# Two of four value projections move into the first two chunks of a linear-attention layer

### Which function is being tuned?

```python
q, k, v = xn @ Wq.T, xn @ Wk.T, xn @ Wv.T
phi_q, phi_k = elu(q) + 1, elu(k) + 1            # per head, chunks of 128
A = where(mask, phi_q @ phi_k.T, 0)
num = A @ v + phi_q @ S_prev                     # S: running sum of phi_k.T @ v
den = A.sum(-1) + phi_q @ Z_prev + EPS
attn = (num / den) @ Wp.T + bp
u = xn @ H                                       # Hadamard, 512 x 512
ffn = quantise_4bit(u) @ ternary(weight).T
out = x + attn + ffn
```

### Which lines change?

The value projection of chunk 2 moves from ahead of chunk 0's scores to between chunk 0's scores and its transposes of u. That of chunk 3 moves from behind chunk 0's transposes to the same place in chunk 1. Both write into `ps_o`. ScalarE's copies of both results move to just ahead of the copy of the transposes in their chunk. Waits are changed to fit.

```diff
@@ -169,7 +169,7 @@
         ps_tern = [ps_t[:], ps_p[3]]
         ps_w = [ps_y[0], ps_y[1], ps_o[:], ps_t[:]]
 
-        ps_v, ps_u = [ps_p[2], ps_p[3], ps_y[0], ps_o[:]], [ps_o, ps_p[0], ps_o, ps_t]
+        ps_v, ps_u = [ps_p[2], ps_p[3], ps_o[:], ps_o[:]], [ps_o, ps_p[0], ps_o, ps_t]
 
         def pairs(ps):
 
@@ -529,7 +529,6 @@
                 act.activation(den[:], ps_y[1][:, 0:DEN_COLS], ACT.Identity, bias=eps_scaled[:, 0:1]).then_inc(den_ready, 1)
                 hadamard_odd(2)
                 hadamard_odd(3)
-                values(2)
 
                 def y_high(j):
                     act.wait_ge(y_ready, TILES * i + j + 1)
@@ -537,12 +536,12 @@
                     act.activation(y_hi[:, j % 2, :], y_sb[:, 0, :], ACT.Copy).then_inc(yhi_ready, 1)
 
                 for j in range(TILES):
+                    if j < 2:
+                        values(j + 2)
                     act.wait_ge(qt_full, TILES * i + j + 1)
                     wait(act, ffn_full, TILES * i + j - 1)
                     act.activation(qt[:, j % 2, :], ps_qt, ACT.Copy, bias=-ROUND_LOW).then_inc(qt_ready, 1)
-                    if j == 0:
-                        values(TILES - 1)
-                    else:
+                    if j:
                         y_high(j - 1)
                     act.wait_ge(ffn_full, TILES * i + j + 1)
                     act.wait_ge(u_small, 5 * (TILES * i + j + 1))
@@ -880,9 +879,9 @@
                     if t == 1 and first:
                         pe.wait_ge(ternt_done, KC)
                     elif t == 2:
-                        wait(pe, y_ready, TILES * i)
+                        pe.wait_ge(u_pairs, 2 * (TILES * i + 3))
                     elif t == 3:
-                        pe.wait_ge(u_pairs, 2 * (TILES * i + 3))
+                        pe.wait_ge(ffn_drained, TILES * i + 1)
                     split_product(ps_v[t], [
                         (xt[:, k, cols(t)], wt[:, k, :]) for k in range(KC)
                         for xt, wt in ((xt_hi, wv_hi), (xt_hi, wv_lo), (xt_lo, wv_hi))]).then_inc(v_full, 1)
@@ -914,7 +913,6 @@
                 denominators()
                 hadamard(2)
                 hadamard(3)
-                project_v(2)
 
                 def scores(j):
 
@@ -936,7 +934,6 @@
                     pe.wait_ge(had_done, 1)
                     pe.wait_ge(sdiag_ready, TILES * i + j + 1)
                     if j == 0:
-                        pe.wait_ge(v_ready, TILES * i + 3)
                         pe.wait_ge(den_ready, i + 1)
                     else:
                         pe.wait_ge(y_ready, TILES * i + j)
@@ -976,6 +973,8 @@
                 for j in range(TILES):
                     scores(j)
 
+                    if j < 2:
+                        project_v(j + 2)
                     pe.wait_ge(u_ready, TILES * i + j + 1)
                     pe.wait_ge(s_ready, 5 * i + j + 1)
                     if j:
@@ -983,17 +982,13 @@
                     for k in range(KC):
                         last_t = pe.transpose(ps_qt[:, cols(k)], u_low16[:, j, k * P:(k + 1) * P], ident16[:])
                     last_t.then_inc(qt_full, 1)
-                    if j == 0:
-                        project_v(TILES - 1)
                     if j >= 2:
                         project_out(i, j - 2)
                     carried_values(j)
 
                     key_values(j)
-                    if j == 0:
-                        pe.wait_ge(v_ready, TILES * (i + 1))
-                    elif j == 1:
-                        pe.wait_ge(ffn_drained, TILES * i + 1)
+                    if j < 2:
+                        pe.wait_ge(v_ready, TILES * i + j + 3)
                     else:
                         pe.wait_ge(both_ready, TILES * i + j - 1)
                     for k in range(KC):
```

### Where does the old version spend its time?

The page is one execution under the profiler, slowest core; times in us unless marked ns, Lnnn a source line. Parts: engine busy times, 40 slices in busy tenths (PEclk is TensorE's granted clock), DMA queues, the critical chain, the costliest instruction groups (busy, mean ns, idle before and its releaser), DMA issues.

```text
span 2156.6 us, 64154 instructions
## 1 busy us (share of the span) xinstructions
PE 2066.7 (96%) x25170; PEld 1150.4 (53%) x25170; DVE 1712.8 (79%) x3146; ACT 1077.3 (50%) x1847; POOL 1306.6 (61%) x1258
## 2 busy tenths in 40 slices
PE   4999999999999999999999999999999999999998
PEld 3555555555555555555555555555555555555554
DVE  7877778887778877788877788777788777888776
ACT  4455545555445545445554455454455554555543
POOL 5665566655666655666556666656656556665565
PEclk8999999999999999999999999999999999999999
DMA  3232213332123331133321233311233221333212
GB/s 123 61 80 65 58 35 78 78 78 54 45 58 78 78 74 50 32 78 78 78 59 56 42 78 78 78 51 37 70 78 78 64 58 35 78 78 78 54 45 60
DMA packets 190860, 141.27 MB, mean 66 GB/s; under 512 B 147056, under 2 KB 147184, under 8 KB 190832
## 3 DMA queue, kind: packets, MB, share of 16 engines
q1 hardware_dynamic: 190832, 140.88, 25.8%
HBM read 72.68 MB, written 34.60 MB: 50 GB/s over the span
## 4 chain that ended last, share of the span: by engine, by line
PE 75%; DVE 8%; issue 6%; POOL 5%; ACT 4%; DMA 1%; POOLq 0%; DVEq 0%; ACTq 0%; SPq 0%
PE ps_r L827 29%; PE ps_o L827 19%; PE ps_y L970 6%; PE ps_o L1000 6%; PE ps_r L930 5%; PE ps_y L947 4%; POOL u_round L350 3%; PE ps_r L789 3%; PE ps_t L958 2%; PE ps_t L984 2%; POOL s_diag L395 2%; DMA kt_hi<-k_hi 1%; DVE u_pair L691 1%; ACT phi_e L499 1%; ACT phi_e L494 1%
## 5 line engine op out<-in xcount | busy, mean ns | idle before, releaser
L357 POOL TENSOR_TENSOR o_sb<-both,xb 128x512 f32<-128x512 f32 x128 | 162.1, 1267 | 338.3 <-DVE both L583 338.3
L735 DVE TENSOR_TENSOR a_sb<-ps_r,causal 128x512 f32<-128x512 f32 x512 | 317.8, 683 | 34.2 <-PE ps_r L930 34.2
L494 ACT ACTIVATE phi_e<-ps_r,g_neg 128x512 f32<-128x512 f32 x256 | 175.9, 687 | 321.3 <-PE ps_r L827 317.7
L403 POOL TENSOR_TENSOR k_lo<-phi_k,k_hi 128x512 f16<-128x512 f32 x128 | 170.6, 1333 | 180.0 <-ACT k_hi L503 180.0
L663 DVE SCALAR_TENSOR_TENSOR phi_k<-phi_e,phi_scale,phi_z 128x512 f32<-128x512 f32 x128 | 162.5, 1270 | 127.4 <-ACT phi_e L499 127.4
L550 ACT ACTIVATE ffn<-ps_o,tok_scale 128x512 f32<-128x512 f32 x128 | 88.0, 688 | 315.7 <-PE ps_o L1000 164.0
L419 POOL TENSOR_TENSOR y_lo<-y_sb,y_hi 128x512 f16<-128x512 f32 x128 | 148.0, 1156 | 121.8 <-ACT y_hi L537 121.8
L350 POOL TENSOR_TENSOR u_round<-u_pair 128x256 f32<-128x256 f32 x256 | 180.8, 727 | 53.2 <-DVE u_pair L691 50.8
L496 ACT ACTIVATE phi_z<-ps_r,phi_scale,g_qk 128x512 f32<-128x512 f32 x256 | 197.3, 771 | 0.0
L683 DVE TENSOR_TENSOR z_cum<-z_cum,phi_q 128x512 f32<-128x512 f32 x128 | 184.3, 1440 | 15.0
L827 PE MATMUL ps_r<-xt_hi,wk_hi 128*128 128x512 f16 x512 | 194.1, 379 | 2.0 <-DVE wp_lo L634 2.0
(11 more groups left out here) (200 smaller groups left out, 4670.0 us busy)
## 6 DMA issues: line engine op xcount, KB each, us to landing
x_in<-in_L_attn_x_dram SPq DMA_DIRECT2D x32, 1024.0 KB, 7.1
z_cum<-den_rows SPq DMA_DIRECT2D x128, 256.0 KB, 4.5
out_dram<-o_sb SPq DMA_DIRECT2D x32, 1024.0 KB, 5.2
kt_hi<-k_hi SPq DMA_TRANSPOSE x128, 2.5
kt_lo<-k_lo SPq DMA_TRANSPOSE x128, 2.4
phi_q<-in_L_attn_Wq_dram SPq DMA_DIRECT2D x1, 1024.0 KB, 7.4
phi_k<-in_L_attn_Wk_dram SPq DMA_DIRECT2D x1, 1024.0 KB, 9.7
z_cum<-in_L_attn_Wv_dram SPq DMA_DIRECT2D x1, 1024.0 KB, 11.8
```

The costliest lines, as they stand in the source:

```text
L357: pool.tensor_tensor(o_sb[:, t, :], both[:, 0, :], xb[:, t, :], ALU.add).then_inc(o_ready, 1)
L403: pool.tensor_tensor(k_lo[:, m, :], phi_k[:, m, :], k_hi[:, m, :], ALU.subtract).then_inc(klo_ready[m], TILES)
L494: act.activation(phi_e[:, m % 2, :], ps_p[m % 2], ACT.Relu, scale=g_neg[:, w:w + 1]).then_inc(parts, 1)
L735: dve.tensor_tensor(a_sb[:, m, :].rearrange("p (h n) -> p h n", h=HPB), ps_r[:, :, m * CHUNK:(m + 1) * CHUNK], causal[:, :].unsqueeze(1).b ...
```

### How long did it take before?

| | before |
|---|---|
| time, median of 3 runs | 2158.54 us (2157.59 to 2158.54) |
| the profiled execution's own time | 2158.27 us |
| its span in the trace | 2156.6 us |
| TensorE (PE) busy | 2066.7 us, 96% |
| VectorE (DVE) busy | 1712.8 us, 79% |
| GpSimd (POOL) busy | 1306.6 us, 61% |
| ScalarE (ACT) busy | 1077.3 us, 50% |

### Did it help?

Change in run time: +4.4%.

The changed kernel takes 2251.88 us (median of 4 runs, 2250.55 to 2254.14) against 2158.07 us: slower, ratio 1.0437, 95% interval 1.0419 to 1.0456. That is 93.8 us, or 2.9 us for each of the 32 groups.

The account below looks back on a forecast made before the run. TensorE, busy 96% of the span, bounds the kernel. Per group +2.6 (held scores) - 1.5 (filled wait) + 0.9 (small waits) - 0.2 (chunk 1 slack) = +1.8 us; times 32, 56 us: 2211 us, range 2193 to 2222.

Parts of the forecast that it names:

- The held scores: Ahead of chunk 0's first scores, which wait for the last butterfly: about 2.6 us of new TensorE idle per group.
- The wait ahead of the transposes: Ahead of u's first transposes: the 1.5 us wait in every group is filled by the third value projection.
- The small waits: Key values wait for qt in both chunks, as ScalarE copies the values first: 0.45 us of idle each.
- The sum without the clock: All waits per group, with 0.2 us off for slack in chunk 1: +1.8 us, over 32 groups 56 us.
- The other side: Scores start right behind hadamard(3); only small waits paid, 0.8 us per group, about 2133 us; chance of faster 0.04.

### Why was the prediction wrong?

The forecast was 2211 us, with a range up to 2222; measured were 2251.9. The direction was right and the account of the waits nearly so. The step that failed is the sum: it priced idle time at its own length alone ("+2.6 - 1.5 + 0.9 - 0.2 = +1.8 us" per group of 512 tokens, for 32 groups), with no term for what the idle does to TensorE's clock. That missing term measured 38 us.

**Main cause.** Two things make the 93.8 us. 56 us come from the order of the work on TensorE: with 11 unread matmuls laid into the new idle, all waits downstream unchanged and the clock at 0.994, the kernel took 2214.05 us against 2158.09. The other 38 us come from the granted clock: without those matmuls it is 2251.88 us. In the trace of the changed kernel the clock goes from 1.00 to 0.50 (2.4 to 1.2 GHz) towards the end of the 2.47 us of idle ahead of the first scores, or within 0.8 us behind it, in 20 of the 30 groups whose starts can be told apart. What follows runs at half speed for some 3 us, in two groups for some 6: the scores, where the clock had fallen before them, take 2.09 instead of 1.17 us, and the third projection behind them is slowed too.

**The held scores.** Forecast: about 2.6 us of new idle, since the first scores wait for the last butterfly (VectorE's step behind the Hadamard products) and nothing the butterfly hangs on moves. Measured: 2.47 us in each of 32 groups, 78.4 us in all. Right.

**The wait ahead of the transposes.** Forecast: the 1.5 us are filled by the third projection. Right; TensorE's 46.4 us there are gone.

**The small waits.** Forecast: 0.45 us ahead of the key values in both first chunks, as ScalarE copies the values ahead of the transposes. Measured: 0.40 each. Right.

**The sum without the clock.** Forecast: +1.8 us per group; times 32 that is 57.6 us, where the prediction wrote 56. Groups whose clock stayed up took 67.34 us instead of 65.63, so +1.71, or 55 us in all. Right in size. But the terms are not what each change costs by itself. With the scores released 2.5 us earlier the undisturbed groups still took 67.24 us: chunk 0 then ends when VectorE has quantised and masked, and the idle only moved there. What the fourth projection's move costs at full clock was measured alone: chunk 0, which then waits for VectorE, became only 1.24 us shorter, what follows it 2.85 us longer, and the group grew by 1.61 us. With the third projection moved alone, and the fourth left in chunk 0, the waits cost 0.96 us per group, near the forecast's own +2.6 - 1.5.

**The clock.** No term was given for it, and no reason for leaving it out. Before, 1.5 us of idle stood in every group beside a mean granted clock of 0.996, so that trace alone showed no such cost. The third projection moved alone, with the 2.47 us of idle, ran at a mean clock of 0.971 and took 2242 us; there the clock fell in all 30 groups, which were longer by the same amount, 1.7 us of it by the clock in the one looked at. "TensorE: Matmul & The Clock Gate" in the Trainium skill, Part 1, gives half rate and full rate as the two states of TensorE's clock gate; the trace agrees, with 1.00 and 0.50, and values between only in stretches that hold a change. The same page gives the spacing of matmuls of 512 columns as 426.7 ns at the lower clock and 215.7 ns at the upper; here they begin 0.43 us apart at 0.50 and 0.22 us apart at 1.00.

**The other side.** Named as the way to be faster was that the scores start right behind the Hadamard products because the last butterfly comes sooner, for about 2133 us. The last butterfly did not come sooner. Releasing the scores alone by a weaker wait gave 2215.6 us, so an earlier start of the scores is not enough. No run made the butterfly itself come sooner, which would also bring forward the quantising behind it; that case stays open.

### What carries over to other kernels?

Before moving matmuls out of a place with no idle in the trace, ask what they hide there; and when a new idle of TensorE comes out of the sum, price what runs behind it at half clock too, as the 2.47 us here took another 1.2 us per group on average (38 us over 32 groups). Work moved out of a stretch that another engine paces buys little there (1.24 us for 2.6 here) and costs its full length where TensorE is the limit. Unread matmuls in the idle tell the wait's cost from the clock's in one run.

### What did the runs show of the hardware that was not expected?

The same idle of 2.47 us, at the same place in the loop, did not always lower the clock: it did in 20 of 30 groups in the changed kernel and not in 10, and with the third projection moved alone in all 30. The idle of 1.50 us that stood in every group before the change left the clock at 1.00 in all 30 groups there. With the fourth projection moved alone the same 1.50 us is followed by a wait of some 0.35 us instead of that projection; 12 of 30 groups were longer than the others by 0.5 to 0.7 us, and in each of these the clock was seen to fall to 0.50 within 3 us of the end of the first idle. Why one group is hit and the next is not was not settled.
